# Self attention's projections in four banks and a new order, four context places, and a reordered feed-forward head

**Profile.** How to read it: one execution, slowest core, us unless ns; L and a number is a source line. 1 busy time by engine, 2 the same in 40 slices (tenths; PEclk the granted TensorE clock), 3 DMA queues, 4 the chain that set the end, 5 groups by cost and what they waited for, 6 DMA issues and landing times.

```text
span 1671.4 us, 40975 instructions
## 1 busy us (share of the span) xinstructions
PE 1602.9 (96%) x16856; PEld 1329.7 (80%) x16856; DVE 1116.7 (67%) x1983; ACT 749.1 (45%) x1402; POOL 632.5 (38%) x515
## 2 busy tenths in 40 slices
PE   5899999999999999989988899999999999999898
PEld 5566888888888888878876678888888888887797
DVE  4487766676666676884545868576676767668743
ACT  2575545444444444431225755355354544544221
POOL 3484424324243332570125834234233342435500
PEclk9999999999999999999999999999999999999999
DMA  4210102011020120121111102021020110202000
GB/s 169 64 42 4 46 21 63 6 56 53 10 63 13 49 68 1 52 82 51 44 59 58 38 1 65 2 63 44 19 63 1 62 44 19 69 13 63 33 15 26
DMA packets 26253, 71.57 MB, mean 43 GB/s; under 512 B 3136, under 2 KB 3392, under 8 KB 26176
## 3 DMA queue, kind: packets, MB, share of 16 engines
q1 hardware_dynamic: 26176, 70.48, 13.5%
HBM read 66.27 MB, written 4.19 MB: 42 GB/s over the span
## 4 chain that ended last, share of the span: by engine, by line
PE 81%; DVE 9%; POOL 4%; ACT 3%; issue 2%; DMA 1%; POOLq 0%; SPq 0%; DVEq 0%; ACTq 0%
PE acc L431 14%; PE acc L432 13%; PE acc L433 13%; PE y L431 9%; PE y L432 9%; PE y L433 9%; PE quad L712 5%; PE quad L741 4%; PE y L725 2%; POOL prob L1784 1%; POOL w_lo L1759 1%; DVE psum_ L1447 1%; POOL prob L1790 1%; DVE xn_lo L1258 1%; DVE kspace L1433 1%
## 5 line engine op out<-in xcount | busy, mean ns | idle before, releaser
L1763 POOL TENSOR_TENSOR qkrs<-qkve,mhalf 128x10 f32<-128x10 f32 x64 | 125.0, 1953 | 324.8 <-DVE qkve L1409 324.8
L431 PE MATMUL acc<-w_hi,xn_hi 128*128 128x512 f32 (+1 forms) x576 | 227.9, 396 | 10.5 <-DVE xn_lo L1258 10.5
L431 PE MATMUL y<-w_hi 128*128 128x512 f32 x576 | 228.3, 396 | 8.4 <-DVE x L1454 6.0
L433 PE MATMUL y<-w_hi,w_lo 128*128 128x512 f32 x576 | 224.5, 390 | 0.0
L432 PE MATMUL y<-w_lo,w_hi 128*128 128x512 f32 x576 | 224.4, 390 | 0.0
L432 PE MATMUL acc<-w_lo,xn_hi 128*128 128x512 f32 (+1 forms) x576 | 221.6, 385 | 0.0
L433 PE MATMUL acc<-w_hi,xn_lo 128*128 128x512 f32 (+1 forms) x576 | 219.8, 382 | 0.0
L1759 POOL TENSOR_TENSOR w_lo<-stage,w_hi 128x1024 fp32r<-128x1024 f32 (+1 forms) x88 | 171.3, 1955 | 85.0 <-ACT w_hi L900 80.9
L1334 DVE TENSOR_TENSOR x<-y,x 128x512 f32<-128x512 f32 x128 | 88.3, 690 | 141.8 <-PE y L433 141.8
L1403 DVE TENSOR_REDUCE qkss<-kspace 128x4 f32<-128x512 f32 x128 | 87.3, 682 | 108.8 <-ACT kspace L939 108.1
L431 PE MATMUL acc<-w_hi,cx_hi 128*128 128x256 f32 x512 | 149.7, 292 | 1.7 <-DVE xn_lo L1258 1.7
(11 more groups left out here) (145 smaller groups left out, 3766.0 us busy)
## 6 DMA issues: line engine op xcount, KB each, us to landing
stage<-in_w_cross SPq DMA_DIRECT2D x64, 512.0 KB, 3.5
stage<-in_w_cross SPq DMA_DIRECT2D x32, 256.0 KB, 2.9
stage<-in_w_ffn SPq DMA_DIRECT2D x16, 512.0 KB, 3.5
x<-in_x SPq DMA_DIRECT2D x8, 512.0 KB, 3.9
stage<-in_w_self SPq DMA_DIRECT2D x8, 512.0 KB, 4.6
kt<-in_ctx SPq DMA_DIRECT2D x16, 256.0 KB, 2.8
out_x<-x SPq DMA_DIRECT2D x16, 256.0 KB, 2.0
stage<-in_w_self SPq DMA_DIRECT2D x4, 256.0 KB, 4.2
```

Of the source, the lines that this page charges most:

```text
L431: nc.tensor.matmul(target, l_hi, r_hi, start=first, stop=False)
L433: return nc.tensor.matmul(target, l_lo, r_hi, start=False, stop=last)
L1763: return nc.gpsimd.tensor_tensor(target, source, mhalf[:, 0:width], ALU.pow)
```

**Timings so far.**

| | before |
|---|---|
| median of three runs | 1674.78 us (1672.73 to 1674.94) |
| the profiled execution's own time | 1673.2 us |
| its span in the trace | 1671.4 us |
| PE busy | 1602.9 us (96%) |
| PEld busy | 1329.7 us (80%) |
| DVE busy | 1116.7 us (67%) |
| ACT busy | 749.1 us (45%) |
| POOL busy | 632.5 us (38%) |
| mean granted TensorE clock | 0.993 of full speed |
| granted clock, 20 to 40 us and 840 to 860 us | 0.91 and 0.90 |
| PE busy, 0 to 9 us | 0.03 us |
| PE busy, 720 to 740 us and 860 to 880 us | 15.81 and 15.18 us of 20 |

**Reference program.**

```python
x = x + self_attention(layernorm(x))           # 32 heads of 16, 8 key/value heads, causal
x = x + cross_attention(layernorm(x), ctx)     # 32 heads of 128, 8 key/value heads, RMS norm on q and k
x = x + ffn(layernorm(x))                      # the feed-forward part:
    routing = sum(top_k(h @ gate_w, 2))
    shared  = relu(h @ up_w) ** 2 @ down_w                     # 512 -> 1024 -> 512
    routed  = ((h @ fc1_w) @ expert_w * routing) @ fc2_w       # 512 -> 256 -> 256 -> 512
    ffn     = layernorm(shared + routed) * gamma + beta
```

**Change tried.** The results of `kv0` to `kv3` and of the first four query products go to the four banks of `quad` instead of `acc`, with semaphores of their own (`proj_rdy`, `proj_out`). TensorE, ScalarE and VectorE interleave norms, `kv`, queries and context transposes in a new order in both halves, and the products wait for each weight piece rather than for the last one. The product that folds the expert weights (`fold_experts`), with its two parts, moves from self attention's start into the projections. Context tiles get four places instead of two. The first two tiles of x are loaded singly, and the initial semaphore increments move from SyncE to GpSimd. In the feed-forward head the last two weight pieces change places, `norm(5)` is transposed ahead of `up(0, 3)`, and GpSimd adds beta between its other tasks rather than in one block. The diff below is cut; of the orders on ScalarE and VectorE it shows the new one only (the old ones stand in the kernel above).

```diff
-ACC1 = 4 * NT + 6
+ACC1 = 3 * NT + 6
 ...
-FIRST = ("*ln0 *ln1 *kv0 *ln2 *ln3 *kv1 *ln4 *ln5 *kv2 *ln6 *ln7 *kv3 "
-         "*q0 *ctx0 *ctx1 *q1 *ctx2 *ctx3 *q2 *ctx4 *ctx5 *q3 *ctx6 *ctx7 " + SELF_END)
-BETWEEN = (FFN + " *ln0 *ln1 latt3 up30 up31 up32 up33 *ln2 *ln3 *ln4 *ln5 *kv0 *kv1 *kv2 *q0 *q1 *ln6 *ln7 *kv3 "
-           "*ctx0 *ctx1 *q2 *ctx2 *ctx3 *ctx4 *q3 *ctx5 *ctx6 *ctx7 " + SELF_END)
+FIRST = ("*ln0 *ln1 *ln2 *ln3 *ln4 *ln5 *ctx0 *ctx1 *ln6 *ln7 "
+         "*ctx2 *ctx3 *ctx4 *ctx5 *ctx6 *ctx7 " + SELF_END)
+BETWEEN = (FFN + " *ln0 *ln1 latt3 up30 up31 up32 up33 *ln2 *ln3 *ln4 *ln5 *ctx0 *ctx1 *ctx2 *ctx3 *ln6 *ln7 "
+           "*ctx4 *ctx5 *ctx6 *ctx7 " + SELF_END)
 ...
+PROJ = [{name: n for n, name in enumerate(names.split())}
+        for names in ("kv0 kv1 q0 q1 kv2 q2 kv3 q3", "kv0 kv1 q0 kv2 q1 q2 kv3 q3")]
 ...
-        ctile = kt[:].rearrange("p (r d) -> p r d", r=2)
 ...
+        ctile = [kt[:, 0:D], kt[:, D:2 * D], prob[:, 4, :], prob[:, 5, :]]
 ...
-            if 3 <= n < 7:
-                return (dn_hi, dn_lo)[part][:, (n - 3) * 1024:(n - 2) * 1024], 1024
+            if n in (3, 4, 5, 7):
+                down = min(n - 3, 3)
+                return (dn_hi, dn_lo)[part][:, down * 1024:(down + 1) * 1024], 1024
 ...
         @block.sync
         def _(sp):
-            for c in credited:
-                sp.sem_inc(c.sem, c.n0 * c.by)
 ...
-                if i >= 2:
-                    sp.wait_ge(acc_rdy.sem, at(acc_rdy, A1[half][f"ctx{i - 2}"] + 1))
+                if i >= 4:
+                    sp.wait_ge(acc_rdy.sem, at(acc_rdy, A1[half][f"ctx{i - 4}"] + 1))
                 elif half:
                     sp.wait_ge(sc_rdy.sem, Place(3, half - 1).at(sc_rdy, 0))
-                sp.dma_start(ctile[:, i % 2, :], ctx_in[half, i]).then_inc(ctx_ld[i % 2].sem, 16)
+                sp.dma_start(ctile[i % 4], ctx_in[half, i]).then_inc(ctx_ld[i % 4].sem, 16)
 ...
-                for t in (2 * i, 2 * i + 1):
-                    sp.wait_ge(x_st[t].sem, at(x_st[t], 0))
-                sp.dma_start(x[:, 2 * i:2 * i + 2, :], x_in[half, 2 * i:2 * i + 2].rearrange("t p d -> p t d")
-                             ).then_inc(x_ld[i].sem, 16)
+                if half:
+                    for t in (2 * i, 2 * i + 1):
+                        sp.wait_ge(x_st[t].sem, Place(1, half).at(x_st[t], 0))
+                if i == 0:
+                    sp.dma_start(x[:, 0, :], x_in[half, 0]).then_inc(x_ld[0].sem, 16)
+                    sp.dma_start(x[:, 1, :], x_in[half, 1]).then_inc(x_ld[4].sem, 16)
+                else:
+                    sp.dma_start(x[:, 2 * i:2 * i + 2, :], x_in[half, 2 * i:2 * i + 2].rearrange("t p d -> p t d")
+                                 ).then_inc(x_ld[i].sem, 16)
 ...
-                for n, source in enumerate((4, 5, 6, 0, 1, 2, 3, 7)):
+                for n, source in enumerate((4, 5, 6, 0, 1, 2, 7, 3)):
 ...
             load_attention_pieces(place, w_self, (3,))
+            load_ctx(0, 2)
+            load_ctx(0, 3)
             load_constants()
             load_attention_pieces(place, w_self, (4, 5))
-            for i in range(2, NT):
+            for i in range(4, NT):
                 load_ctx(0, i)
 ...
+            def proj_bank(half, name):
+                n = PROJ[half][name]
+                if n >= 4:
+                    pe.wait_ge(proj_out.sem, Place(1, half).at(proj_out, n - 3))
+                return quad[:, n % 4]
             def self_kv(half, m):
                 at = Place(1, half).at
-                if m == 0:
-                    pieces_split(Place(1, half), 1)
-                for i in (2 * m, 2 * m + 1):
+                to = proj_bank(half, f"kv{m}")
+                for t in range(2):
+                    i = 2 * m + t
                     evacuated(pe, at, A1[half][f"ln{i}"])
-                project_kv(at, A1[half][f"kv{m}"], m, xn_hi, xn_lo)
+                    for k in range(KC):
+                        if i == 0 and k % 2 == 0:
+                            pieces_split(Place(1, half), k // 2)
+                        w = slice(W_KV + k * 256, W_KV + (k + 1) * 256)
+                        ins = split_mm(to[:, t * 256:(t + 1) * 256],
+                                       xn_hi[:, k, i * P:(i + 1) * P], xn_lo[:, k, i * P:(i + 1) * P],
+                                       w_hi[:, w], w_lo[:, w], k == 0, k == KC - 1)
+                ins.then_inc(proj_rdy.sem, 1)
             def self_query_part(half, n, k):
 ...
+                if n == 0 and k % 2 == 0:
+                    pieces_split(Place(1, half), 2 + k // 2)
                 if r == 0 and k == 0:
-                    pieces_split(Place(1, half), 3)
                     for i in range(4 * s, 4 * s + 4):
                         evacuated(pe, at, A1[half][f"ln{i}"])
-                number = A1[half][f"q{n}"]
-                to = acc_bank(at, number) if k == 0 else acc[number % 2]
+                if s == 0:
+                    number = PROJ[half][f"q{n}"]
+                    to = proj_bank(half, f"q{n}") if k == 0 else quad[:, number % 4]
+                else:
+                    number = A1[half][f"q{n}"]
+                    to = acc_bank(at, number) if k == 0 else acc[number % 2]
                                k == 0, k == KC - 1)
                 if k == KC - 1:
-                    ins.then_inc(acc_rdy.sem, 1)
+                    ins.then_inc((acc_rdy if s else proj_rdy).sem, 1)
             def self_queries(half, n):
                 for k in range(KC):
@@ -555,61 +583,74 @@
 ...
             def first_projections():
-                for m in range(CHUNKS):
-                    first_norm(0, 2 * m)
-                    first_norm(0, 2 * m + 1)
-                    self_kv(0, m)
-                for n in range(REP):
-                    self_queries(0, n)
-                    transpose_ctx(0, 2 * n)
-                    transpose_ctx(0, 2 * n + 1)
+                norms(0, 0)
+                self_kv(0, 0)
+                norms(0, 2)
+                self_kv(0, 1)
+                self_queries(0, 0)
+                norms(0, 4)
+                self_queries(0, 1)
+                contexts(0, 0)
+                self_kv(0, 2)
+                norms(0, 6)
+                self_queries(0, 2)
+                contexts(0, 2)
+                self_kv(0, 3)
+                contexts(0, 4)
+                fold_experts()
+                contexts(0, 6)
+                self_queries(0, 3)
             def second_projections():
-                first_norm(1, 4)
-                first_norm(1, 5)
-                for m in range(3):
-                    self_kv(1, m)
+                self_kv(1, 0)
+                norms(1, 4)
+                self_kv(1, 1)
                 self_queries(1, 0)
+                contexts(1, 0)
+                self_kv(1, 2)
+                contexts(1, 2)
                 self_queries(1, 1)
-                first_norm(1, 6)
-                first_norm(1, 7)
+                norms(1, 6)
+                self_queries(1, 2)
+                contexts(1, 4)
                 self_kv(1, 3)
-                transpose_ctx(1, 0)
-                transpose_ctx(1, 1)
-                self_queries(1, 2)
-                transpose_ctx(1, 2)
-                transpose_ctx(1, 3)
-                transpose_ctx(1, 4)
+                contexts(1, 6)
                 self_queries(1, 3)
-                transpose_ctx(1, 5)
-                transpose_ctx(1, 6)
-                transpose_ctx(1, 7)
 ...
             def self_attention(half):
                 place = Place(1, half)
                 at = place.at
-                evacuated(pe, at, A1[half]["kv2"])
-                evacuated(pe, at, A1[half]["kv3"])
+                pe.wait_ge(proj_out.sem, at(proj_out, PROJ[half]["kv3"] + 1))
 ...
-                    fold_experts()
 ...
-                        pieces_split(place, 7)
+                        pieces_split(place, 6)
 ...
-                    if i == 0:
-                        pieces_split(place, 6)
                     pe.wait_ge(y_free.sem, at(y_free, i - 1))
                     for f in range(INNER // P):
+                        if i == 0 and f in (0, 6):
+                            pieces_split(place, 5 if f == 0 else 7)
 ...
                 norm(4)
                 up(0, 2)
+                norm(5)
                 up(0, 3)
-                norm(5)
                 latent(1)
 ...
             def self_kv(half, m):
-                at, n = Place(1, half).at, A1[half][f"kv{m}"]
-                act.wait_ge(acc_rdy.sem, at(acc_rdy, n + 1))
-                nc.scalar.copy(kv[:, 2 * m:2 * m + 2, :], acc[n % 2][:].rearrange("p (t c) -> p t c", t=2)
-                               ).then_inc(acc_free[n % 2].sem, 1)
+                at, n = Place(1, half).at, PROJ[half][f"kv{m}"]
+                act.wait_ge(proj_rdy.sem, at(proj_rdy, n + 1))
+                nc.scalar.copy(kv[:, 2 * m:2 * m + 2, :], quad[:, n % 4].rearrange("p (t c) -> p t c", t=2)
 ...
```

(172 more changed lines are left out.)

72 lines of the change are left out of this document (8 added, 64 removed).

**Forecast.** TensorE was taken as the bound, busy 1602.9 of 1671.4 us. Savings of 1.5 + 7.1 + 7.6 + 6 + 3 = 25.2 us, less 4, took 1674.8 to about 1654 us, range 1644 to 1665.

**Effect.** The edit saved 2.5% of the run time.

| | before | after |
|---|---|---|
| median of five runs (lowest to highest) | 1673.44 us (1669.15 to 1674.94) | 1631.24 us (1630.37 to 1633.12) |
| ratio | | 0.9753, 95% interval 0.9737 to 0.9769 |
| profiled execution, its span | 1673.2, 1671.4 us | 1630.37, 1628.6 us |
| mean granted clock | 0.993 | 0.999 |

A forecast was written before the change was run, and what follows sets the result against it.

The forecast's parts named there:

- the 1.4 us in which context transposes waited for a query's bank: At the head: context transposes wait 1.4 us for a query's bank; this goes, as part of 7.1 us saved there.
- 3 us for everything else: Slices around the removed gaps have a granted clock below 1; fewer gaps may return 3 us, an estimate.
- 22.2 us counted: TensorE's waits expected to go: 1.5 and 7.1 us at the head, 7.6 where halves meet, 6 in the feed-forward heads.
- The head: 8.6 us forecast: At the head: first transposes start 1.5 us earlier, and waits for low parts and a bank go, 7.1 us in all.
- The meeting of the halves: 7.6 us forecast: Where the halves meet: two context tile waits go, 3.7 us, and about 3.9 us of waits for low parts.
- The feed-forward head: 6 us forecast: In both halves: up03 covers the 2.5 us wait before the second latent product, perhaps part of 1.3 us; 3 us each.
- The 4 us taken off for the softmax chains: Behind each head the softmax chain may give some of the saving back; 4 us taken off the 25.2 us sum.
- The way to slower: ScalarE and VectorE work in order; some 14 new hand-overs wait 2 us longer each, 28 us, about 1682 us; chance 0.02.

**Why the prediction was right in direction and half the size.**

**The main cause.** The change saves 42.2 us. Some 21 us come from self attention's new order together with the banks of its own. With all else of the change kept, old order and shared banks took 1652.0 us, own banks alone 1642.6 us, the new order alone 1648.3 us, and both 1631.2 us. So the order is worth 3.7 us on shared banks and 11.4 us on own ones; banks alone are worth 9.4 us, and 7.7 us come only with both; these medians of four or five runs make each difference good to some 2 us. The order counts the expert product's new place with it. The prediction gave the banks only the 1.4 us in which context transposes waited for a query's bank; taking them away from the changed kernel costs 17.1 us. An order puts a block of products between a transposed tile and the product that reads it; but with two banks in strict turn that next block needs the bank which the transposed tile still holds: in the kernel with the new order and shared banks, a query product that reads none of the tiles just transposed waits 0.48 us for its bank. The other 21 us (1673.4 against 1652.0) are the rest of the change: 6.5 us in the head, 6.1 us up to the first feed-forward result, 4.5 us where the halves meet and 4.3 us in the last stage, counted between the first scores, the first result's root, the last scores and the end. The feed-forward part alone took 7.8 us off the kernel before.

**Direction and place: right.** TensorE was taken to be the bound, so that idle time removed at the seams is time saved. The saving lies at the seams (18.1, 5.8, 14.8 and 4.1 us by stage), and the softmax stage behind the first head, from its first scores to GpSimd's first root in cross attention, took 98.1 us before and after (68.1 to 166.2 us against 50.0 to 148.1 us).

**The step that failed most: a wait was priced at its idle time.** The prediction added up idle rows, allowed 3 us for everything else and took 4 us off. By the profiled executions the kernel got 42.8 us faster; the 21.6 us that were missing are 12.1 us of busy time (15.1 against 3), 5.5 us of idle time and the 4 us. TensorE's idle time did fall about as counted (22.2 us counted, 27.7 us measured), but its busy time, for the same products, fell by 15.1 us. That has two parts.
- The clock. Stretches behind waits ran at a lower granted clock (0.72 at 849 to 855 us, 0.66 at 888 to 893 us). Before, six stretches of about 3.4 us ran at the lower level (1.2 GHz) while TensorE worked; after the change none did. At half pace they cost at most 10 us (6 x 3.4 / 2, an estimate), and the mean clock, from 0.993 to 0.999, gives the same (0.007 x 1671.4 - 0.001 x 1628.6). Putting 50 unread products into the waits of the kernel before, and no wait taken away, left two such stretches instead of six and saved 5.1 us, though it computed more. So the term of 3 us was too small, by some 2 to 7 us.
- The filling and draining of TensorE at each wait, which was not counted. A pair of context transposes up to the next product took 2.05 us before and a pair of norms 0.79 us after; of that difference of 1.26 us only 0.82 us had stood in the rows as idle. What the clock leaves of the 15.1 us, 5 us or more, is put down to this by subtraction: in the head busy time fell by 4.7 us, and its one lowered stretch explains at most 1.7. No kernel measured it by itself.

**The head: 8.6 us forecast, 18.1 us measured.** The start moved by 2.8 us (first transposes at 8.97 and 6.13 us) and not by 1.5; no kernel separates the single first tiles from the moved increments. Idle time fell by 13.4 us (22.98 to 9.54), since the smaller waits were left out: 0.7 us for kv's bank, 0.8 us at the key transposes, 1.45 us behind the expert product. The 0.8 us before the second tile's transposes went as well, but that wait is there in three other kernels with the same start. Busy time fell by 4.7 us (44.72 to 40.06), which the forecast did not place there. The waits before kv0 and kv1 stayed, as said: 3.0 us.

**The meeting of the halves: 7.6 us forecast, 14.8 us measured.** Idle time fell by 8.3 us, about as counted; the rest is 6.5 us of busy time, which was not. The waits for context tiles went (3.7 us). Four places are enough for that: in the old order on shared banks none of these waits is left with four places, and 3.4 us of them with two. But they are not needed: with two places instead of four the changed kernel takes 1631.16 us, the same, since a block of products between the pairs covers a load that takes 2.8 us to land. The four places are worth nothing measurable in this order.

**The feed-forward head: 6 us forecast, 7.8 us measured** with that part alone in the kernel before. The waits of 2.5 and 1.3 us went in both halves. It also brought a cost that was not foreseen, two new waits of 0.9 us for `latt_lo` in either half: adding beta on GpSimd now falls together with VectorE's last step on a result tile, and twelve of its sixteen executions go from 0.75 to 1.71 us.

**The 4 us taken off for the softmax chains: wrong.** The stage behind the first head kept its length (98.1 us), and the stage behind the second got 4.1 us shorter, so nothing was given back.

**The way to slower** (14 new hand-overs of 2 us) did not happen: new at the seams are one wait of 1.4 us for a context's low part and the four for `latt_lo` (3.7 us), 5.1 us in all.

**What to carry to other kernels.**

Where one engine is busy for 96% of the span, price a wait on it at more than its idle time: add the lost overlap at both of its sides (here 0.44 us for one pair of transposes) and read the granted clock of the few microseconds behind it. A new order of work pays in full only when the covering block has a buffer that the covered one doesn't hold, so test order and buffers in all four combinations before crediting either (here 3.7, 9.4 and 20.8 us of 1652.0). Work that a slack engine does at another time can still hit the bound one through a third: here beta on GpSimd slowed VectorE, and TensorE waited.

**What the runs showed of the hardware.**

- The lowered clock shows only some time after TensorE has resumed. In the kernel before, after a wait of 2.49 us where the halves meet, it ran from 849.71 us at 0.12 us a product, and went to 0.21 us at 850.98 us for some 3 us. With 8 unread products in that wait the clock stayed at 1.00. Lowered stretches also came at new places: at 28.6 and 987.8 us with the unread products, and at 167.1 us with the feed-forward part alone. So the effect of one wait can't be told from that wait alone. The Trainium skill, "TensorE: Matmul & The Clock Gate", section "What's actually happening", has the two levels of 1.2 and 2.4 GHz; the trace agrees, with a granted clock of 0.50 in the lowered stretches. The spacing of 256-column products is 0.21 us there, which is 1.2 GHz, and 0.12 us at the full level, which is 2.1 GHz and so somewhat slower than the columns alone would take.
- In the first 4.2 to 4.4 us of products (13.57 to 17.98 us before, 10.21 to about 14.4 us after) the spacing is also 0.21 us, though windows there show a granted clock of 1.00. The trace's records of the clock begin only at 18.1 and 14.5 us, where the spacing changes; ahead of them the spacing is the only witness.
- VectorE's multiply and add of two SBUF tiles of 128x512 takes 0.75 us alone and 1.71 us when GpSimd's addition of the same size (1.29 us) began 0.12 us earlier. The Trainium skill, "SBUF — State Buffer", section "SBUF: two separate sides", states that a VectorE operation with two SBUF inputs and a GpSimd operation that reads SBUF exclude each other for a whole instruction; the trace agrees in kind, since the difference of 0.96 us is near the 1.17 us that GpSimd still needed. Beta at another place was not tried.
